# Low-rank factors padded to 32 rows, placed in four row groups and four column groups

### Which function is being tuned?

```python
def qat_lora_linear(x, W, b, A, B):          # A: (16, in), B: (out, 16)
    base = jnp.einsum('bsi,oi->bso', x, fake_quant_weight(W)) + b
    lora = jnp.einsum('bsr,or->bso', jnp.einsum('bsi,ri->bsr', x, A), B)
    return base + 2.0 * lora

xn = _layernorm(x)                           # (16, 4096, 1024)
xx = xn shifted by one time step
k, v, r = (xn * m + xx * (1 - m)) @ W.T      # for Wk, Wv, Wr with their own m
s = (sigmoid(r) * wkv(time_decay, time_first, k, v)) @ Wo.T
h = gelu(qat_lora_linear(xn, W_fc, b_fc, A_fc, B_fc))          # 1024 -> 4096
g = silu(qat_lora_linear(h, W_proj, b_proj, A_proj, B_proj))   # 4096 -> 1024
return x + s * g
```

### What was edited?

The rank of 16 is padded with zeros to 32. `M1` now writes four copies of its 32 rows, one in each quarter of the partitions, since its factor is repeated four times. The W_fc stage goes in groups of four blocks: the main products of four banks first, then four 32-row matmuls, each from another quarter of the rows and into another bank, then four GELUs. The transposes and mixes for the next chunk stand behind groups 0 to 3 instead of blocks 3, 8, 13 and 18. `M2`'s 32 matmuls are dealt to four column groups of one bank, eight each; the sum over the four is left to the last factor, which is repeated four times and now has 128 rows. All four factors come in one array of 128 x 4096 (2 MB) with one load and one conversion.

```diff
-        DMA("sync", f"st{i0}", st[i0].full[:, 0:128], d_afc[:, :], [], [st[i0](0, 128)])
-        ... (three more loads and four conversions)
+        DMA("sync", f"st{i0}", st[i0].full[:, :], d_lora[:, :], [], [st[i0]()])
+        V(lambda e: e.tensor_copy(lora().ap, st[i0]().ap), [st[i0]()], [lora()])
...
-        mid1 = sb("mid1", T, BF16, R)
-        mid2 = sb("mid2", T, BF16, R)
+        mid1 = sb("mid1", T, BF16)
+        mid2 = sb("mid2", T, BF16)
...
                         for fb in range(FB):
-                            a = a_pj(fb * R, (fb + 1) * R)
-                            PE(lambda e, fb=fb, a=a, M2=M2: e.matmul(
-                                M2.ap[0:R, :], a.ap, hb[fb].ap, start=(fb == 0),
-                                stop=(fb == FB - 1)), [a, hb[fb]], [M2], fb == FB - 1)
+                            a = a_pj(fb)
+                            c = fb % 4
+                            PE(lambda e, fb=fb, a=a, c=c, M2=M2: e.matmul(
+                                M2.ap[32 * c:32 * c + 32, :], a.ap, hb[fb].ap,
+                                start=(fb < 4), stop=(fb >= FB - 4)),
+                               [a, hb[fb]], [M2], fb == FB - 1)
...
-                    M1.ap[0:R, :], a.ap, xq.ap, start=(q == 0), stop=(q == 7)),
+                    M1.ap, a.ap, xq.ap, start=(q == 0), stop=(q == 7)),
...
-            for fb in range(FB):
-                H = bank()
-                mm8(H, wtile(s_fc, "fc", fb), xb, True, False, False)
-                bt = b_fc(fb * 128, fb * 128 + 128)
-                PE(lambda e, bt=bt, H=H: e.matmul(
-                    H.ap, bt.ap, mid1().ap, start=False, stop=True),
-                   [bt, mid1()], [H], True)
-                S(lambda e, fb=fb, H=H: e.activation(
-                    out=hb[fb].ap, in_=H.ap, func=AF.Gelu, scale=sfc.ap,
-                    bias=bfc(fb, fb + 1).ap), [H, sfc, bfc(fb, fb + 1)], [hb[fb]])
-                if j + 1 < NCH and fb in (3, 8, 13, 18):
-                    g = (fb - 3) // 5
-                    transpose_x(j + 1, g)
-                    mix(j + 1, 2 * g)
-                    mix(j + 1, 2 * g + 1)
+            for g4 in range(8):
+                Hs = [bank() for _ in range(4)]
+                bt = b_fc(g4)
+                for c in range(4):
+                    mm8(Hs[c], wtile(s_fc, "fc", 4 * g4 + c), xb, True, False, False)
+                for c in range(4):
+                    PE(lambda e, bt=bt, c=c, H=Hs[c]: e.matmul(
+                        H.ap, bt.ap[32 * c:32 * c + 32, :],
+                        mid1().ap[32 * c:32 * c + 32, :], start=False, stop=True),
+                       [bt, mid1()], [Hs[c]], c == 3)
+                for c in range(4):
+                    fb = 4 * g4 + c
+                    S(lambda e, fb=fb, H=Hs[c]: e.activation(
+                        out=hb[fb].ap, in_=H.ap, func=AF.Gelu, scale=sfc.ap,
+                        bias=bfc(fb, fb + 1).ap), [Hs[c], sfc, bfc(fb, fb + 1)],
+                      [hb[fb]])
+                if j + 1 < NCH and g4 in (0, 1, 2, 3):
+                    transpose_x(j + 1, g4)
+                    mix(j + 1, 2 * g4)
+                    mix(j + 1, 2 * g4 + 1)
```

More of the change, by code:

```diff
@@ L117, in build_nc @@
     d_bpj = din("d_bpj", [128, 8])
[L118 to L121, removed]
+    d_lora = din("d_lora", [128, 4096])
     d_w = {n: din("d_w" + n, [CB, 128, 1024]) for n in ("k", "v", "r", "o")}
@@ L214, in build_nc, with a_fc, a_pj, b_fc @@
         one = sb("one", 1)
[L215 to L218, removed]
+        lora = sb("lora", 4096, BF16)
+        def a_fc(q):
+            return lora(q * 128, q * 128 + 128)
+        def a_pj(fb):
+            return lora(1024 + fb * 32, 1024 + fb * 32 + 32)
+        def b_fc(g):
+            return lora(2048 + g * 128, 2048 + g * 128 + 128)
+        def b_pj(b):
+            return lora(3072 + b * 128, 3072 + b * 128 + 128)
         car = sb("car", 24)
@@ L624, in build_nc @@
                         for fb in range(FB):
-                            a = a_pj(fb * R, (fb + 1) * R)
-                            PE(lambda e, fb=fb, a=a, M2=M2: e.matmul(
-                                M2.ap[0:R, :], a.ap, hb[fb].ap, start=(fb == 0),
-                                stop=(fb == FB - 1)), [a, hb[fb]], [M2], fb == FB - 1)
-                        S(lambda e, M2=M2: e.activation(out=mid2().ap, in_=M2.ap[0:R, :],
-                                                 func=AF.Copy, scale=tpj.ap[0:R, :]),
-                          [M2, tpj], [mid2()])
+                            a = a_pj(fb)
[4 more added lines that the diff above has]
+                               [a, hb[fb]], [M2], fb == FB - 1)
+                        S(lambda e, M2=M2: e.activation(out=mid2().ap, in_=M2.ap, func=AF.Copy,
+                                                        scale=tpj.ap), [M2, tpj], [mid2()])
                         load_xy(j - 1, 0)
@@ L639, in build_nc @@
                             g == 0, False, True)
-                    bt = b_pj(b * 128, b * 128 + 128)
+                    bt = b_pj(b)
                     PE(lambda e, bt=bt, Gp=Gp: e.matmul(
@@ L681, in build_nc @@
             for q in range(8):
-                a = a_fc(q * R, (q + 1) * R)
+                a = a_fc(q)
                 PE(lambda e, q=q, a=a, M1=M1, xq=xb[q]: e.matmul(
-                    M1.ap[0:R, :], a.ap, xq.ap, start=(q == 0), stop=(q == 7)),
+                    M1.ap, a.ap, xq.ap, start=(q == 0), stop=(q == 7)),
                    [a, xb[q]], [M1], q == 7)
-            S(lambda e, M1=M1: e.activation(out=mid1().ap, in_=M1.ap[0:R, :], func=AF.Copy,
-                                     scale=tfc.ap[0:R, :]), [M1, tfc], [mid1()])
+            S(lambda e, M1=M1: e.activation(out=mid1().ap, in_=M1.ap, func=AF.Copy,
+                                            scale=tfc.ap), [M1, tfc], [mid1()])
@@ L762, in proj, with pad32, lora_pack @@
                    .transpose(0, 2, 4, 3, 1).reshape(32, 128, 1024))
-    def lora_a(a, n):
-        return f32(np.asarray(a, dtype=np.float32).reshape(R, n, 128)
-                   .transpose(2, 1, 0).reshape(128, n * R))
+    def pad32(a):
+        return np.concatenate([a, np.zeros((32 - R,) + a.shape[1:], np.float32)])
+    def lora_pack(afc, apj, bfc_, bpj_):
+        o = np.zeros((128, 4, 1024), dtype=np.float32)
+        a1 = pad32(f32(afc)).reshape(32, 8, 128).transpose(2, 1, 0)
+        o[:, 0] = np.tile(a1, (1, 1, 4)).reshape(128, 1024)
+        a2 = pad32(f32(apj)).reshape(32, FB, 128).transpose(2, 1, 0)
+        o[:, 1] = a2.reshape(128, 1024)
+        b1 = pad32(f32(bfc_).T).reshape(32, 8, 4, 128).transpose(2, 0, 1, 3)
+        o[:, 2] = b1.reshape(128, 1024)
+        o[:, 3] = np.tile(pad32(f32(bpj_).T), (4, 1))
+        return f32(o.reshape(128, 4096))
     x = f32(L0_attn_x)
@@ L773 @@
         "d_bpj": cols(L0_ffn_b_proj, 8),
-        "d_afc": lora_a(L0_ffn_A_fc, CB), "d_apj": lora_a(L0_ffn_A_proj, FB),
-        "d_bfcB": f32(np.asarray(L0_ffn_B_fc, dtype=np.float32).T),
-        "d_bpjB": f32(np.asarray(L0_ffn_B_proj, dtype=np.float32).T),
+        "d_lora": lora_pack(L0_ffn_A_fc, L0_ffn_A_proj, L0_ffn_B_fc, L0_ffn_B_proj),
         "d_wk": square(L0_attn_Wk), "d_wv": square(L0_attn_Wv),
```

### Where does the old version spend its time?

How to read it: one execution, slowest core, us unless ns; L and a number is a source line. 1 busy time by engine, 2 the same in 40 slices (tenths; PEclk the granted TensorE clock), 3 DMA queues, 4 the chain that set the end, 5 groups by cost and what they waited for, 6 DMA issues and landing times.

```text
span 4128.9 us, 45737 instructions; the slowest of 8 cores (4117.5 to 4128.9 us)
## 1 busy us (share of the span) xinstructions
PE 3259.5 (79%) x14086; PEld 1315.1 (32%) x14086; DVE 2130.5 (52%) x2889; ACT 1348.6 (33%) x1942; POOL 110.8 (3%) x262
## 2 busy tenths in 40 slices
PE   0004697988889797988889797988889797988989
PEld 0001233433333332433333342333333243333333
DVE  1456646463645546463745546373654546364532
ACT  1232333333333333333333333333333333333332
POOL 0000000000000000000000000000000000000000
PEclk9999798999999898999989898998989898999999
DMA  9744253543535353443535343453535354453533
GB/s 302 252 164 145 69 155 119 147 144 118 158 105 168 105 161 116 143 150 112 161 103 165 108 158 120 135 160 108 158 106 163 112 155 125 131 160 102 155 108 118
DMA packets 294494, 582.66 MB, mean 141 GB/s; under 512 B 31697, under 2 KB 31954, under 8 KB 294242
## 3 DMA queue, kind: packets, MB, share of 16 engines
q1 hardware_dynamic: 234208, 453.74, 36.9%
q10 hardware_dynamic: 60050, 125.99, 8.9%
HBM read 520.89 MB, written 58.72 MB: 140 GB/s over the span
## 4 chain that ended last, share of the span: by engine, by line
PE 43%; DVE 31%; ACT 13%; issue 7%; SPq 3%; DMA 2%; DVEq 1%; ACTq 1%
PE ps L389 35%; PE ps L694 4%; DVE opq L533 3%; DVE opq L531 3%; DVE opq L494 3%; PE ps L626 3%; SPq L194 3%; DVE gg L580 2%; DVE xy L584 2%; ACT sg L564 2%; DVE gg L583 2%; ACT ex L504 2%; ACT sg L573 2%; ACT sg L571 2%; DVE dd L498 2%
## 5 line engine op out<-in xcount | busy, mean ns | idle before, releaser
L389 PE MATMUL ps<-xct,wt 128*128 128x512 bf16 x4096 | 1031.8, 396 | 72.1 <-DVE gg L583 72.1
L389 PE MATMUL ps<-hh,wt 128*128 128x512 bf16 x4096 | 904.9, 379 | 0.0
L697 ACT ACTIVATE hh<-ps,bfc,scl 128x512 bf16<-128x512 f32 x512 | 397.8, 777 | 671.0 <-PE ps L694 670.8
L389 PEld LDWEIGHTS ps<-xct,wt 128*128 128x128 bf16 x4096 | 370.7, 100 | 584.8 <-issue 240.9
L389 PEld LDWEIGHTS ps<-hh,wt 128*128 128x128 bf16 x4096 | 400.8, 98 | 483.2
L389 PE MATMUL ps<-xv,wt 128*128 128x512 bf16 x1024 | 292.0, 437 | 200.0 <-DVE gg L583 200.0
L542 ACT ACTIVATE dn<-dn 128x512 f32<-128x512 f32 x128 | 80.7, 630 | 1107.9 <-DVE dn L540 1107.9
L694 PE MATMUL ps<-mid,b_fc 16*128 16x512 bf16 x512 | 202.4, 395 | 208.0 <-ACT mid L686 208.0
L494 DVE TENSOR_TENSOR_SCAN opq<-ntd,opq,ps 128x512 f32<-128x512 f32 x128 | 163.5, 1277 | 323.8 <-PE ps L389 321.0
L468 DVE TENSOR_TENSOR xdf<-xct 128x512 f32<-128x512 bf16 x128 | 88.2, 689 | 432.7 <-ACT xct L459 432.7
L580 DVE SCALAR_TENSOR_TENSOR gg<-ps,bpjs,sg 128x512 f32<-128x512 f32 x128 | 96.1, 751 | 391.4 <-ACT sg L573 391.4
(11 more groups left out here) (79 smaller groups left out, 3003.6 us busy)
## 6 DMA issues: line engine op xcount, KB each, us to landing
wt<-s_fc SPq DMA_DIRECT2D x512, 256.0 KB, 2.6
wt<-s_pj SPq DMA_DIRECT2D x512, 256.0 KB, 2.8
wt<-s_wk SPq DMA_DIRECT2D x128, 256.0 KB, 2.8
wt<-s_wv SPq DMA_DIRECT2D x128, 256.0 KB, 2.7
wt<-s_wr SPq DMA_DIRECT2D x128, 256.0 KB, 2.7
xnat<-xd ACTq DMA_DIRECT2D x64, 512.0 KB, 5.0
wt<-s_wo SPq DMA_DIRECT2D x128, 256.0 KB, 2.8
xy<-xt ACTq DMA_DIRECT2D x128, 256.0 KB, 2.9
```

What stands on the lines that cost most here:

```text
L389: PE(lambda e, q=q: e.matmul(b.ap, w.ap[:, q * 128:(q + 1) * 128], rhs[q].ap, start=(start and q == 0), stop=(stop and q == 7)), [w, rhs[q ...
L697: S(lambda e, fb=fb, H=H: e.activation(out=hb[fb].ap, in_=H.ap, func=AF.Gelu, scale=sfc.ap, bias=bfc(fb, fb + 1).ap), [H, sfc, bfc(fb, fb ...
```

### How long did it take before?

| what | before |
|---|---|
| time, median of 3 runs | 4134.03 us (4132.33 to 4136.86) |
| profiled execution | 4130.54 us, span of the slowest core 4128.9 us |
| spans of the 8 cores | 4117.5 to 4128.9 us |
| TensorE matmul busy | 3259.5 us (79%), 14086 instructions |
| TensorE weight load busy | 1315.1 us (32%), overlaps the matmuls |
| VectorE busy | 2130.5 us (52%) |
| ScalarE busy | 1348.6 us (33%) |
| chain that ended last | PE 43%, DVE 31%, ACT 13%, issue 7% |

### Faster or slower?

Run time went down by 7.8%.

The kernel took 3814.12 us (median of 4 runs, three of them 3809.38, 3811.75 and 3816.50 us) against 4133.73 us before: a ratio of 0.9222, 95% interval 0.9204 to 0.924, which is 322 us less. In the profiled execution the spans of the eight cores lie between 3800.7 and 3807.8 us.

What follows compares the result with a forecast made beforehand. It took TensorE to bound the W_fc stage except its start, and VectorE's chain with ScalarE the attention stage. Savings of 14.5 and 4.4, together 19 us x 16 = 302, plus 5 prologue: about 3840; predicted 3845, 3790 to 3935 in 8 of 10.

Steps and rivals of the forecast that it cites:

- TensorE bounds the W_fc stage but for the wait at its start: W_fc stage: TensorE sets the pace, except that it stands still 11.92 us at the start for the late mid1.
- three more blocks fit into that wait: Start of W_fc: main products of four blocks instead of one fit inside the wait for mid1, 3.57 us cold, then less.
- The forecast for stage and wait: W_fc stage with its starting wait: 14.5 us a chunk saved, less the first group's four low-rank matmuls and some cold clock.
- `M2` stands ahead of VectorE's chain in the attention stage: Attention stage: exponentials VectorE needs stand behind mid2, which waits for M2; a shorter M2 brings the chain forward 4.4 us.
- The 5 us for the prologue: Prologue: the 2 MB load and its conversion add about 5 us.
- The two prices for the four low-rank matmuls of a group: W_fc groups: four low-rank matmuls take about 0.5 us side by side, about 1.1 without overlap, instead of 1.72.
- The time forecast for no overlap at all: If neither row nor column groups overlap, M2 stays at 7 us, some 10 us a chunk are left: 3975 us.
- `M2` in four column groups: M2's matmuls ahead of mid2: 2.6 us instead of 7.00, bringing mid2 and VectorE's chain forward by 4.4 us.
- 7 x 1.2 = 8 us: W_fc stage, the seven groups behind the first: 1.2 us saved in each by low-rank matmuls running side by side.
- its last step from there to 3845: End of the sum: the text said about 3840 us after adding the prologue, then predicted 3845 us.
- The other side: W_fc groups: switches drain the array, bunched GELUs hold banks, 2 us net loss in each of 8 groups; near 4200; slower 0.03.

### Why was the prediction right?

The time, 3814 us, lies in the predicted range of 3790 to 3935, some 31 us under the forecast of 3845.

**The main cause** is that in each chunk the way from `mid1` (ScalarE's copy of the W_fc stage's first low-rank product) to `mid2` (that of `M2`), which TensorE sets, became 20.5 us shorter (84.6 to 64.1 on the mean of the first 15 chunks), and that nothing behind it took this back: the way from `mid2` to the next `mid1` stayed at 148.5 us, so the period of a chunk fell from 233.1 to 212.6 us. It has three parts, measured one by one:

- **The order, 151 us.** With four main products ahead of four low-rank matmuls, on the old kernel with its 16-row factors, the time fell to 0.9634 of the old one. One part is that TensorE now works through four blocks while ScalarE's `mid1` waits for VectorE's gating, so that its wait fell from 11.92 to 6.16 us. In the changed kernel with the first group alone put back into the old order the wait was 12.18 us and the kernel took 105 us more. The other part is that four low-rank matmuls in a row cost less than four single ones even in one row group: a group of four blocks takes 8.01 us instead of 8.64. In the seven groups behind the first that is 4.4 us a chunk, by estimate some 70 of the 151 us.
- **The row groups, 89 us.** With all four low-rank matmuls of a group in one row group, a group of four blocks took 8.02 us and the kernel 89 us more; in four row groups a group took 7.38 us.
- **The column groups, 89 us.** `M2`'s 32 matmuls took 7.02 us in one column group, and the kernel 89 us more; in four they took 1.84 us. Because ScalarE's exponentials stand in its list behind `mid2`, VectorE's wait in the first block changed with them, 11.75 against 6.61 us.

Against them, the prologue ended 4.8 us later on the median of the eight cores. How much of that is due to the 2 MB array is not shown, since the kernel with the old prologue and the new order ended its own 3 us later too.

**Step by step.** That TensorE bounds the W_fc stage but for the wait at its start, and that three more blocks fit into that wait, was right: TensorE was done with the 32 main matmuls of the first four blocks 6.16 us before `mid1` released the next. The forecast for stage and wait, 14.5 us a chunk, measured 15.3 (from 87.49 to 72.19 us between the first main product and the next chunk's first k product). That `M2` stands ahead of VectorE's chain in the attention stage, so that its gain is kept although that stage is paced by VectorE, was right: the kernel with `M2` alone put back into one column group was 89 us slower. The 5 us for the prologue do not contradict the 4.8 measured, but no run tests them by themselves.

The two prices for the four low-rank matmuls of a group were right as well: side by side they were put at 0.5 us, without overlap at 1.1 us and before at 1.72. A group of four blocks took 7.38, 8.02 and 8.64 us; less 6.90 us for its 32 main products (the time of 32 full matmuls in a row), that is about 0.5, 1.1 and 1.7 us. The time forecast for no overlap at all, some 3975 us, was close to the kernel with the order alone, 3983 us.

**What was off** is small and went one way. `M2` in four column groups was put at 2.6 us and took 1.84; that is 12 us in sixteen chunks. In the W_fc stage the seven groups were counted as 7 x 1.2 = 8 us and gave 7 x 1.26 = 8.8; that is 13 us. The sum of the prediction itself gives 4134 - 302 + 5 = 3837 us, and its last step from there to 3845 has no reason; that is 8 us. Together 33 us, and the measured time was 31 under the forecast.

**The other side,** that group switches drain the array and four GELUs at a group's end hold the banks, did not come. (Its price was also summed wrongly: waits of 2 us more than is saved, in 8 groups and 16 chunks, are 256 us over the old time, near 4390 and not 4200.) Four GELUs took 2.78 us and ended well inside the 7.12 us of the next group's main products, which go to other banks. The switches are there, but they are one pair in four blocks now instead of four: a single low-rank matmul between full ones cost 0.43 us where a main one takes 0.216.

The Trainium skill's page "TensorEngine Tiling (Array Packing)", section "Key Properties", says that a change of tiling mode drains TensorE. The trace fits this without showing the drain itself: the single 16-row matmul costs 0.43 us, and four in a row cost about 1.1 us instead of 1.7, against 0.86 for four full ones.

The page "TensorE: Matmul & The Clock Gate" of the Trainium skill, Part 3 (section "Measured speedup vs the span model"), gives 3.07x for four 32-row tiles at 512 columns. The runs here come near it: from the start of the four to the next main product it is 0.97 us in one row group and 0.33 us in four, 2.9x; with the switch ahead of them counted too (a group's time less its main products), 1.12 and 0.48 us, it is about 2.3x.

### What carries over to other kernels?

Small side matmuls cost more than their length where they stand one by one between full ones and where one of them waits for another engine: collect them, let the full products that need nothing run first, and then place them in different row or column groups. Look at what stands behind such a matmul in another engine's list before calling a stage bound by that engine: here 5.2 us of `M2` a chunk were worth 89 us in 16 chunks, in a stage that VectorE paces. When a change reorders and packs at once, run the order alone, since here it made almost half of the gain with no new layout.

### What did the runs show of the hardware beyond what was expected?

Column groups overlap almost fully although each of the four streams its own 128 x 512 data: 32 matmuls in 1.84 us instead of 7.02, 3.8x for four groups.

The clock did not give back what the shorter wait might suggest. Before the change the granted clock was 0.50 in the 12 us wait and for the 4 us behind it, the lower of the two levels (1.2 GHz). The windows show the busy time of PE, PEld, DVE, ACT and POOL, then the granted clock and the DMA columns:

```profile
2094.75:2106.67 11.92, 0.00 (x1) 0.04 (x1) 8.03 (x12) 3.96 (x6) 0.00 (x0) 0.50 0.03 13
2106.67:2111.00 4.33, 4.33 (x10) 1.18 (x10) 0.00 (x0) 2.06 (x2) 0.00 (x0) 0.50 0.30 84
```

After it, these windows cover the wait and what follows it:

```profile
1966.50:1972.40 5.90, 0.00 (x0) 0.00 (x0) 3.22 (x5) 2.04 (x3) 0.00 (x0) 0.66 0.05 20
1972.50:1976.00 3.50, 3.27 (x16) 1.68 (x18) 0.00 (x0) 2.78 (x4) 0.00 (x0) 0.50 0.50 174
1976.00:1984.00 8.00, 8.00 (x40) 3.38 (x39) 5.45 (x8) 2.42 (x4) 0.00 (x0) 0.83 0.21 69
1984.00:2029.00 45.00, 44.62 (x231) 19.73 (x233) 16.34 (x24) 19.18 (x27) 0.00 (x0) 1.00 0.43 141
```

A wait of 6.16 us was also followed by work at 0.50, and the transposes and the second group then took 10.54 us (1973.05 to 1983.59) against 7.83 in the kernel with the first group in the old order, where they came later and warm. This chunk is the worst: over fifteen chunks it was 8.9 to 10.5 us, 9.8 in the mean. So about 2 us a chunk are still paid for the wait, only by other work.
